# Level 3 relative attention: each head's 8 dimensions held four times, as high and low float32r parts

## Time and profile before

| | |
|---|---|
| three timed runs | 559.08, 560.24, 587.76 us |
| median | 560.24 us |
| span of the profiled execution (slowest core; its own time is given by no view but as this span) | 556.2 us |
| spans of the 8 cores | 547.2 to 556.2 us |
| mean granted TensorE clock, by core | 0.960 to 0.973 |
| PE busy | 480.1 us (86%), 6010 instructions |
| DVE busy | 377.5 us (68%), 891 instructions |
| ACT busy | 311.5 us (56%), 667 instructions |
| POOL busy | 176.0 us (32%), 165 instructions |
| rel_d<-s_raw, 8 DMAs | 768.0 KB each, 4.3 us to landing |
| s_rel<-rel_d, 8 DMAs | 512.0 KB each, 5.3 us to landing |

### The profile page before, as it was taken

How to read it: one execution, slowest core, us unless ns; L and a number is a source line. 1 busy time by engine, 2 the same in 40 slices (tenths; PEclk the granted TensorE clock), 3 DMA queues, 4 the chain that set the end, 5 groups by cost and what they waited for, 6 DMA issues and landing times. The chain is left out here.

```text
span 556.2 us, 15097 instructions; the slowest of 8 cores (547.2 to 556.2 us)
## 1 busy us (share of the span) xinstructions
PE 480.1 (86%) x6010; PEld 331.2 (60%) x6010; DVE 377.5 (68%) x891; ACT 311.5 (56%) x667; POOL 176.0 (32%) x165
## 2 busy tenths in 40 slices
PE   5997569897866799999999899999999887798985
PEld 3996256665632466756566565665656665365664
DVE  4755667766366467787887867767687745758863
ACT  4543324555434276766767678686776834644442
POOL 1530324102005161523525335152351601512440
PEclk9899769999988799999999999999999989899999
DMA  8952180000031610170134017017110101678700
GB/s 226 260 168 63 37 224 20 1 11 21 1 82 29 195 41 3 31 223 24 31 105 140 17 22 238 3 31 215 32 28 7 40 3 43 185 234 281 242 2 11
DMA packets 29270, 49.62 MB, mean 89 GB/s; under 512 B 4752, under 2 KB 22032, under 8 KB 28304
## 3 DMA queue, kind: packets, MB, share of 16 engines
q1 hardware_dynamic: 28928, 48.52, 30.4%
q10 hardware_dynamic: 272, 0.13, 0.1%
HBM read 35.82 MB, written 6.42 MB: 76 GB/s over the span
## 5 line engine op out<-in xcount | busy, mean ns | idle before, releaser
L1095 POOL TENSOR_TENSOR s_cs<-s_cs,s_sn 128x512 f32<-128x512 f32 x56 | 70.7, 1271 | 184.0 <-DVE s_sn L1165 184.0
L1104 POOL TENSOR_TENSOR s_qn<-s_cs,s_rn 128x512 f32<-128x512 f32 x52 | 54.8, 1063 | 36.7 <-DVE s_rn L1183 36.7
L991 ACT ACTIVATE s_sq<-psum 128x512 f32<-128x512 f32 x56 | 33.4, 597 | 48.2 <-PE psum L805 47.7
L805 PE MATMUL psum<-l_wqkv,s_ya 128*128 128x512 f32 x84 | 47.2, 662 | 8.7 <-DVE s_sn L1165 5.6
L1161 DVE TENSOR_TENSOR s_cs<-psum,s_tab 128x512 f32<-128x512 f32 x56 | 38.4, 685 | 14.7 <-ACT s_sq L991 14.5
L805 PE MATMUL psum<-s_wqkv,s_ya 128*128 128x512 f32 x84 | 43.7, 615 | 0.9 <-DVE s_sn L1165 0.7
L794 PE MATMUL psum<-pack_first,s_qn 128*128 128x128 f32 x224 | 36.2, 285 | 8.6 <-POOL s_qn L1104 6.7
L1047 ACT ACTIVATE s_va<-psum 64x256 f32<-64x256 f32 x96 | 36.4, 379 | 12.3 <-PE psum L805 11.3
L1081 ACT ACT_TABLE_LOAD x32 | 41.1, 1283 | 0.6
L1176 DVE TENSOR_REDUCE s_ss<-s_sq 128x8 f32<-128x512 f32 x56 | 36.7, 679 | 3.5 <-ACT s_sq L991 2.9
L1165 DVE TENSOR_TENSOR s_sn<-psum,s_tab 128x512 f32<-128x512 f32 x56 | 38.0, 679 | 0.0
(11 more groups left out here) (409 smaller groups left out, 1149.2 us busy)
## 6 DMA issues: line engine op xcount, KB each, us to landing
rel_d<-s_raw SPq DMA_DIRECT2D x8, 768.0 KB, 4.3
s_vb<-s_va SPq DMA_DIRECT2D x72, 65.0 KB, 2.0
l_wqkv<-in_l_wqkv SPq DMA_DIRECT2D x3, 1536.0 KB, 10.0
s_wqkv<-in_l_wqkv SPq DMA_DIRECT2D x3, 1536.0 KB, 10.2
s_rel<-rel_d SPq DMA_DIRECT2D x8, 512.0 KB, 5.3
s_w<-in_l_w SPq DMA_DIRECT2D x8, 384.0 KB, 9.3
s_wo<-in_l_wo SPq DMA_DIRECT2D x6, 512.0 KB, 9.0
s_expert_weights<-in_l_wg SPq DMA_DIRECT2D x8, 192.0 KB, 5.4
```

What stands on the lines that cost most here:

```text
L805: pe.matmul(wide_bank(kind, u), ya[:, tile(s)], wqkv[(s // 2) % 2][:, cols(i * U + g, BANK)], start=True, stop=True).then_inc(sem(done), 1)
L991: act.activation(sq[:, kind, :], wide_bank(("q", "k")[kind], u), ACT.Square).then_inc(sem(("q_squared", "k_squared")[kind]), 1)
L1095: engine.tensor_tensor(cs[:, kind, u % 3, :], cs[:, kind, u % 3, :], sn[:, kind, u % 2, :], ALU.add).then_inc(sem(("q_sum", "k_sum")[kind] ...
L1104: engine.tensor_tensor(qn[:, kind, u % 2, :].rearrange("p (h d) -> p h d", h=8), cs[:, kind, u % 3, :].rearrange("p (h d) -> p h d", h=8), ...
```

```diff
         if kind == "probs":
             return sem("probs"), 2 * i + j + 1
-        return sem({"back": "o", "turn": "oT", "v": "v_kept", "out": "done", "q": "q_kept", "k": "k_kept"}[kind]), j + 1
-
-    qu = st.sb("qu", [P, QUAD, LEN])
-
-    qv = st.sb("qv", [P, H // QUAD, LEN])
-    kS = st.sb("kS", [P, H // QUAD, LEN])
+        if kind == "q":
+            return sem("q_sum"), 2 * j + 2
+        return sem({"back": "o", "turn": "oT", "v": "v_kept", "out": "done", "k": "k_kept"}[kind]), j + 1
+
+    def sb_r(name, shape):
+        return st.ctx.enter_context(nc.sbuf_tensor(f"{st.tag}_{name}", shape, mybir.dt.float32r))
+
+    qu, qv, kS = (sb_r(n, [P, H // QUAD, LEN]) for n in ("qu", "qv", "kS"))
+    rS = sb_r("rS", [P, H // QUAD, BANK])
+    query_sum = st.sb("query_sum", [P, 2, BANK])
+    high = sb_r("high", [P, 4, BANK])
     vp = st.sb("vp", [P, TILES, H, ROW])
     sp = st.sb("sp", [P, 3, 2, BANK])
     prT = st.sb("prT", [P, 2, 8, P])
     o = st.sb("o", [P, TILES, P])
     oT = st.sb("oT", [P, LEN])
     wq, wk, wr = (st.sb(n, [P, H, ROW]) for n in ("wq", "wk", "wr"))
-    rS = st.sb("rS", [P, H // QUAD, BANK])
     bias = st.sb("bias", [P, H // QUAD, 2])
+    low_parts = st.sb("low_parts", [P, 2])
...
+    def low_rows(which):
+        return low_parts[:, which:which + 1]
+
+    def repeated(engine, wide, i):
+        return engine.tensor_copy(wide[:, :, :].rearrange("p h (i d) -> p h i d", d=DH),
+                                  over(w[:, i, :], [DH, H], [0, QUAD], [1, DH]))
+
     def pad_weights(dve):
-        dve.memset(bias[:, :, :], 0.0).then_inc(sem("bias_zero"), 1)
-        dve.memset(wr[:, :, :], 0.0).then_inc(sem("r_zero"), 1)
-        dve.wait_ge(sem("r_zero"), 1)
-        dve.tensor_copy(wr[:, :, 0:DH], w[:, 3, :].rearrange("p (h d) -> p h d", d=DH)).then_inc(sem("r_weights"), 1)
+        for which, columns in enumerate(([ROW, 4], [2 * DH, 8])):
+            width = 2 * DH if which == 0 else DH
+            dve.tensor_reduce(low_parts[:, which:which + 1], over(core.c["ident"][:, width:], columns, [1, width]), AX.XY,
+                              ALU.add).then_inc(sem("low_parts"), 1)
+        repeated(dve, wr, 3).then_inc(sem("r_weights"), 1)
 
     def positions(pe, i):
 
         pe.matmul(psum[:, i, :], wide_weights(wr, i), core.c["l3_remb"][:, :], start=True,
                   stop=True).then_inc(sem("r_in"), 1)
 
+    def high_positions(act, i):
+        act.wait_ge(sem("low_parts"), 2)
+        act.wait_ge(sem("r_in"), i + 1)
+        act.activation(high[:, i, :], psum[:, i, :], ACT.Copy, scale=low_rows(1)).then_inc(sem("r_high"), 1)
+
     def keep_positions(dve, i):
-        dve.wait_ge(sem("r_in"), i + 1)
-        dve.tensor_copy(rS[:, i, :], psum[:, i, :]).then_inc(sem("rS"), 1)
+        dve.wait_ge(sem("r_high"), i + 1)
+        dve.tensor_tensor(rS[:, i, :], psum[:, i, :], high[:, i, :].bitcast(F32), ALU.subtract).then_inc(sem("rS"), 1)
...
             if 2 * n + c >= 1:
                 pe.wait_ge(sem("added"), 2 * n + c)
             else:
-                pe.wait_ge(sem("q_kept"), 2)
+                pe.wait_ge(sem("qu_kept"), 2)
                 pe.wait_ge(sem("k_kept"), 2)
...
-        sp_.wait_ge(sem("bias_zero"), 1)
         spread = core.dram["l3_cols"].rearrange("(q r d) c -> r d q c", q=4, r=4)
         for r in range(QUAD):
-            sp_.dma_start(bias[ROW * r:ROW * r + DH, :, :], spread[r, :, :, 0:2]).then_inc(sem("bias"), 16)
+            for i in range(QUAD):
...
+                sp_.dma_start(bias[bass.ds(ROW * r + DH * i, DH), :, :], spread[r, :, :, 0:2]).then_inc(sem("bias"), 16)
...
+        def high_query(j):
+            for i, kind in enumerate(("qv", "qu")):
+                act.wait_ge(sem("q_sum"), 2 * j + i + 1)
+                act.activation(high[:, i, :], query_sum[:, i, :], ACT.Copy, scale=low_rows(0)).then_inc(sem(kind + "_high"), 1)
+
+        def high_key(j):
             act.wait_ge(sem("k_in"), j + 1)
-            act.activation(kS[:, 2 * j:2 * j + 2, :], psum[:, TURN, :].rearrange("p (h n) -> p h n", n=LEN),
-                           ACT.Copy).then_inc(sem("k_kept"), 1)
+            if j >= 1:
+                act.wait_ge(sem("k_kept"), j)
+            act.activation(high[:, 2, :], psum[:, TURN, :], ACT.Copy, scale=low_rows(1)).then_inc(sem("k_high"), 1)
...
             for kind, _, j in side[n]:
-                if kind == "k":
-                    key(j)
+                if kind == "q":
+                    high_query(j)
+                elif kind == "k":
+                    high_key(j)
                 elif kind == "v":
...
-        for wide in (wq, wk):
-            last = pool.memset(wide[:, :, :], 0.0)
-        last.then_inc(sem("w_zero"), 1)
-        pool.wait_ge(sem("w_zero"), 1)
         for wide, i in ((wq, 0), (wk, 1)):
-            last = pool.tensor_copy(wide[:, :, 0:DH], w[:, i, :].rearrange("p (h d) -> p h d", d=DH))
+            last = repeated(pool, wide, i)
...
         def query(j):
             at = psum[:, TURN, :].rearrange("p (h n) -> p h n", h=2)
             dve.wait_ge(sem("q_in"), j + 1)
-            dve.wait_ge(sem("bias"), 16 * QUAD)
-            dve.tensor_tensor(qv[:, 2 * j:2 * j + 2, :], at, over(bias[:, 2 * j:, 1:], [2, 2], [0, LEN]), ALU.add
-                              ).then_inc(sem("qv_kept"), 1)
-            dve.tensor_tensor(qu[:, 2 * j:2 * j + 2, :], at, over(bias[:, 2 * j:, 0:], [2, 2], [0, LEN]), ALU.add
-                              ).then_inc(sem("q_kept"), 1)
+            dve.wait_ge(sem("bias"), 16 * QUAD * QUAD)
+            if j >= 1:
+                dve.wait_ge(sem("qv_kept"), j)
+                dve.wait_ge(sem("qu_kept"), j)
+            for i in range(2):
+                dve.tensor_tensor(query_sum[:, i, :].rearrange("p (h n) -> p h n", h=2), at,
+                                  over(bias[:, 2 * j:, 1 - i:], [2, 2], [0, LEN]), ALU.add).then_inc(sem("q_sum"), 1)
+            for i, (low, kind) in enumerate(((qv, "qv"), (qu, "qu"))):
+                dve.wait_ge(sem(kind + "_high"), j + 1)
+                dve.tensor_tensor(low[:, 2 * j:2 * j + 2, :].rearrange("p h n -> p (h n)"), query_sum[:, i, :],
+                                  high[:, i, :].bitcast(F32), ALU.subtract).then_inc(sem(kind + "_kept"), 1)
+
+        def key(j):
+            dve.wait_ge(sem("k_high"), j + 1)
+            dve.tensor_tensor(kS[:, 2 * j:2 * j + 2, :].rearrange("p h n -> p (h n)"), psum[:, TURN, :],
+                              high[:, 2, :].bitcast(F32), ALU.subtract).then_inc(sem("k_kept"), 1)
...
                 if kind == "q":
                     query(j)
+                elif kind == "k":
+                    key(j)
...
                 routed = beside["scalar"](act)
                 for i, norm in enumerate(norms):
                     norm["scalar"](act)
+                    for j in range(2):
+                        attention["high_positions"](act, 2 * i + j)
```

More of the change, by code:

```diff
@@ L2536, in relative @@
             act.activation(dst, at, ACT.Copy).then_inc(sem("raw_act"), 1)
-        def key(j):
+        def high_query(j):
[3 more added lines that the diff above has]
+        def high_key(j):
             act.wait_ge(sem("k_in"), j + 1)
-            act.activation(kS[:, 2 * j:2 * j + 2, :], psum[:, TURN, :].rearrange("p (h n) -> p h n", n=LEN),
-                           ACT.Copy).then_inc(sem("k_kept"), 1)
+            if j >= 1:
+                act.wait_ge(sem("k_kept"), j)
+            act.activation(high[:, 2, :], psum[:, TURN, :], ACT.Copy, scale=low_rows(1)).then_inc(sem("k_high"), 1)
         def value():
@@ L2655, in relative_attention @@
     return {"sync": sync, "tensor": tensor, "scalar": scalar, "gpsimd": gpsimd, "vector": vector,
-            "positions": positions, "keep_positions": keep_positions, "pad_weights": pad_weights, "raw": raw,
+            "positions": positions, "high_positions": high_positions, "keep_positions": keep_positions, "pad_weights": pad_weights, "raw": raw,
             "done": (sem("done"), 1)}
```

## The result

Over 9 runs each the changed kernel takes 566.29 us in the median against 560.4 us; the ratio is 1.0109, 95% interval 1.0076 to 1.0141. It is slower by about 6 us, clear of the noise.

The account below looks back on a forecast made before the run. TensorE was taken to bound level 3 before and after the middle, VectorE in the middle. A 6 us later start less 2, 1.5 and 2 us saved gave about +0.5 us, put as 561.0 us, no change; range 555.0 to 566.5.

Parts of the forecast that it names:

- Twelve more bias loads ahead of the experts' weights: Start of level 3: 12 more loads in the weights' queue, 0.30 us plus 0.04 gap each, delay the chain by 4.2 us.
- The split of the queries: Start of level 3: it follows the weights' splits on ScalarE; 0.6 us there, 0.7 on VectorE and a matmul, +1.8 us.
- TensorE's saving: Level 3's score and position matmuls: some 12 us freed; kept 2 in the first four periods, 1.5 middle, 2 last four.
- The limit named for the middle: Middle of level 3: VectorE and the position rows' round trip set its pace, so it gives only 1.5 us.
- The way to be clearly slower: Start of level 3: TensorE idles 6 us, its clock falls, first periods' TensorE work doubles; about 572 us, chance 0.03.
- The sum: Whole kernel: +6 us late start, minus 2, 1.5 and 2 saved, about +0.5 us, put as no change.

## Why the prediction missed the direction

The forecast was no change, 561.0 us in 555.0 to 566.5. The kernel took 566.29 us: inside the range and within 2%, but slower by 1.09% (0.76 to 1.41), clear of the noise.

The main cause: ScalarE makes the high parts of the first queries only behind its splits of all the experts' weights, and 12 more bias loads put these weights off. So the attention's loop starts so late that the time saved on TensorE does not pay for it. Counted from the stage's first DMA, the first write of position rows moved from 19.3 to 30.3 us, and the stage grew from 85.6 to 92.0 us. With the first queries split ahead of the experts' weights, and nothing else moved, the first write came at 24.2 us, the stage took 86.5 us, and the ratio fell from 1.0109 to 1.0035. With float32 products put back in the changed kernel, and so with the merged matmuls alone taken away, the stage took 98.4 us. So the late start and the added work cost 12.8 us, and the merged matmuls returned 6.4.

- *Twelve more bias loads ahead of the experts' weights, at 0.34 us each, +4.2 us: right within half a us.* The last split of the weights ended 4.5 us later. The price per load was read on an even-numbered core; on the odd-numbered ones it is 0.47 us. With 4 loads in the changed kernel the stage took 88.1 us, 3.9 less. The 12 loads put alone into the kernel before made its stage 93.5 us, 7.9 more, because they put off its first write by 5.9 us and TensorE's clock fell to 0.50 as well, where TensorE bounds the first periods.
- *The split of the queries, put behind the weights' splits on ScalarE, +1.8 us: this is the step that failed.* It counted only the three operations in line: 0.6 us on ScalarE, 0.7 on VectorE, one matmul. Between the last split of the weights and the first write there had been 2.3 us; there were 8.6, so 6.3 more. VectorE takes its instructions in order, and its subtraction waited 7.14 us for ScalarE; behind it stood the router's small operations, 3.5 us, which had run inside the wait for the weights. TensorE's filling matmuls, whose results nobody reads, had run in that wait too and now came after it, 14 of them in 3.01 us. With the first queries split before the weights and nothing else moved, these 8.6 us were 2.2 again.
- *TensorE's saving, 12 us in all, of which 5.5 are kept (2 in the first four periods, 3.5 after them): nearly right.* With float32 products put back it measured 6.4 us. From the first score to the end it was 53.7 against 50.3 us, so 3.4; the other 3.0 lay ahead of the first score. The time of a pair of position products fell from 0.84 to 0.37 us (0.35 was forecast), of a pair of scores from 0.63 to 0.39 (0.25 was forecast). The limit named for the middle, VectorE and the round trip of the position rows, showed: this round trip is in the chain of waits of four cores of eight after the change, of none before, and of none of the six that count with float32 products.
- *The way to be clearly slower, an idle TensorE and a fallen clock:* half right. TensorE stood idle for 10 us and its clock fell to 0.50 on all cores. But with the clock held at 1.00 through the start, by filling matmuls in step with the splits, the first write came 8.5 us after the last split, on five cores, as it does on these cores without the filling, and the ratio was 1.0120. VectorE, busy 5.99 of the 6.5 us after the wait, set the pace there. The Trainium skill, page "TensorE: Matmul & The Clock Gate", section "What's actually happening", says that the array is throttled by default and that activity releases it; by that rule TensorE's idle stretch explains the fallen clock, and these rows agree (0.61 over the idle 10 us, 0.55 in the 6.5 us behind them, 1.00 in the next 12). On one core of the kernel before with 12 more loads it was not so: the clock stood at 0.50 to 0.52 through 16 us in which the records show TensorE busy.
- *The sum:* +6 - 5.5 was forecast, and +12.8 - 6.4 was measured. The first term was 6.8 us too small, and the second gave back 0.9 us of that. Of the 6.8 us, 5.6 are the step that failed (between the last split and the first write the float32 products' kernel took 9.7 - 2.3 = 7.4 us more, against the 1.8 forecast), 0.5 the loads and 0.7 what the change adds behind the first write. That the time still lies inside the range, by 0.2 us, is luck: the start was priced at half of what it cost.

The Trainium skill, page "FP8 and Floating Point Precision", section "TensorE Precision Notes", says that a true float32 product takes four passes through the array, one for each pair of parts. The traces show two instructions for each float32 product and one after the change, and the pairs became faster by 2.3 and 1.6 times, not by four.

Left open: why splitting the queries first and loading the biases in 4 DMAs together give little more (85.7 us, ratio 1.0032) than the first alone (86.5 us, 1.0035); and what a later fall of the clock costs, which five of the eight cores of the changed kernel show: its mean over 4 us falls to 0.50 to 0.63 between 48 and 56 us after the stage's first DMA. From the first score to the end these five took 50.3 us in the median and the other three 49.5. No run took these falls away alone.

## What to carry to other kernels

Before an instruction is made to wait for another engine, look at what stands behind it in its own engine's order: the price is the wait plus everything that used to run inside it, here 3.5 us of the router on top of the wait itself. A tiny DMA costs its issue time (here 0.34 us with the gap on even-numbered cores and 0.47 on odd-numbered ones), and if it stands ahead of the load that the chain waits for, all of it. A saving on the busiest engine of a stage pays only until the next limit, so price the start of a pipeline as carefully as its steady state.

## What was not expected of the hardware

The same small DMA took 0.34 us to issue on the even-numbered cores and 0.47 us on the odd-numbered ones, so 16 of them took 5.8 or about 7.5 us. No run shows why.

A later start cost more than its length where TensorE bounds: 12 small DMAs, put into the kernel before, moved its first write by 5.9 us and made its stage 7.9 us longer, while TensorE's clock stood at 0.50 on all eight cores from 22 to 25 us after the stage's first DMA. On two cores it stayed there longest, and their stage took 97.5 and 99.1 us against 91.0 to 94.0 on the others; on one of them the records show TensorE busy for 16 of 16 us in a row at 0.50 to 0.52. In the changed kernel, filling matmuls that ended 1.9 to 4.0 us before the real work did not keep the clock up.
